# Graph network on one core: some pairs of edge tiles are fetched row by row by SyncE and ScalarE instead of by GpSimd's gather

### What does this kernel compute?

```python
ew = edge_attr @ edge_w + edge_b                       # (E, 256), the same in every layer
inv_cnt = [1 / max(segment_sum(edge_type == i, dst), 1) for i in range(3)]
for l in range(3):
    residual = x
    msg = relu(x[src] * ew)                            # gather one row per edge
    out = 0
    for i in range(3):
        h = segment_sum(msg * (edge_type == i), dst) * inv_cnt[i]
        out += h @ weights[l, i]
    x = residual + relu(out + x @ roots[l] + biases[l])
result = layernorm(x_in + x)
```

### What does the change do?

The ring has 14 slots instead of 20, and six slots of the same size (`xr`) form three buffers for one pair each. Per layer five, six and six pairs are fetched by SyncE with one DMA per row, alternating between two of the buffers, its rows spread evenly over the steps of the layer. In the second and third layer ScalarE fetches three more pairs each into the third buffer, two or three rows per step behind its other work. The row numbers of these pairs are loaded into SBUF once (`rown`); each engine reads eight of them at a time into registers, and each DMA takes its row of x at the address in a register. GpSimd leaves these pairs out. The multiply, ReLU and collect of such a pair are the same, on the other buffer.

```diff
-    XR, SR, TR, AR = 20, 8, 3, 6
+    XR, SR, TR, AR = 14, 8, 3, 6
...
     AHEAD = 6
+    LEAD = 8
+
+    def spread(n, begin):
+
+        return [begin + (NP - 7 - LEAD - begin) * (i + 1) // n + LEAD for i in range(n)]
+
+    sync_from = [12, 2, 2]
+    by_sync = [spread(n, a) for n, a in zip((5, 6, 6), sync_from)]
+    by_act = [[], [100, 228, 352], [100, 228, 352]]
...
+        xr = sb("xr", [128, 2 * 3, D])
+        rown = sb("rown", [128, 128], I32)
...
+        in_ring = [l * NP + q for l in range(L) for q in range(NP) if q not in by_row[l]]
+        ring_place = {Q: i for i, Q in enumerate(in_ring)}
...
+        def rows_of(Q):
+
+            l, q = divmod(Q, NP)
+            if q in by_sync[l]:
+                c = 2 * (sync_pair(l, by_sync[l].index(q)) % 2)
+                return xr[:, c:c + 2, :]
+            if q in by_act[l]:
+                return xr[:, 4:6, :]
+            c = 2 * ring_place[Q] % XR
+            return xg[:, c:c + 2, :]
...
+            def fetch_rows(l, q):
+                a, n = sync_from[l], len(by_sync[l])
+                todo = [min(256 * n, max(0, 256 * n * (p - a) // (NP - 7 - LEAD - a))) for p in (q, q + 1)]
+                for r in range(*todo):
+                    i, m = divmod(r, 256)
+                    u = sync_pair(l, i)
+                    p = 2 * pairs.index(by_sync[l][i]) + m // 128
+                    if u == 0 and m == 0:
+                        eng.wait_ge(s_rn, 16 * len(pairs))
+                    if u >= 2 and m == 0:
+                        eng.wait_ge(s_sc, collected_pair(u - 2))
+                    if m % 8 == 0:
+                        _, vals = nc.values_load_multi_w_load_instructions(
+                            rown[p:p + 1, m % 128:m % 128 + 8], engines=[mybir.EngineType.SP], min_val=0, max_val=N - 1,
+                            skip_runtime_bounds_check_because="a source is a node's number")
+                        numbers.update({m + j: v for j, v in enumerate(vals)})
+                    eng.dma_start(xr[m % 128:m % 128 + 1, 2 * (u % 2) + m // 128, :],
+                                  xs[l][bass.ds(numbers.pop(m), 1), :]).then_inc(s_row[l][u % 2], 16)
...
@@ gpsimd
             def gather(l, j):
-                n = l * NT + j
-                if n >= XR:
-                    eng.wait_ge(s_sc, 2 * ((n - XR) // 2 + 1))
+                G = ring_place[l * NP + j // 2]
+                c = 2 * G + j % 2
+                if c >= XR:
+                    eng.wait_ge(s_sc, 2 * (in_ring[G - XR // 2] + 1))
...
                     for j in range(2 * AHEAD, NT):
-                        gather(l, j)
+                        if j // 2 not in by_row[l]:
+                            gather(l, j)
...
@@ scalar
+            def fetch_rows(l, q):
+                for i, p in enumerate(by_act[l]):
+                    begin = by_act[l][i - 1] + 4 if i else 8
+                    todo = [256 * min(p - LEAD - begin, max(0, w - begin)) // (p - LEAD - begin) for w in (q, q + 1)]
+                    for m in range(*todo):
...
+                        eng.dma_start(xr[m % 128:m % 128 + 1, 4 + m // 128, :],
+                                      xs[l][bass.ds(numbers.pop(m), 1), :]).then_inc(s_rowa[l], 16)
...
                             for k in starting(q, 14):
                                 norm(k)
+                        fetch_rows(l, q)
```

More of the change, by code:

```diff
@@ L209, in gnn_program @@
         s_g = sems("s_g", XR)
+        s_rn = sem("s_rn")
+        s_row = [sems(f"s_row{l}_", 2) for l in range(L)]
+        s_rowa = sems("s_rowa", L)
         s_e, s_m, s_r, s_S, s_sc, s_acc = (sem(n) for n in ("s_e", "s_m", "s_r", "s_S", "s_sc", "s_acc"))
@@ L253, in attrs, with sync_pair, tile_rows, wait_rows @@
             return 16 * (g // 3 + 1) + (16 if g % 3 == short % 3 and g >= short else 0)
+        by_row = [sorted(by_sync[l] + by_act[l]) for l in range(L)]
+        in_ring = [l * NP + q for l in range(L) for q in range(NP) if q not in by_row[l]]
+        ring_place = {Q: i for i, Q in enumerate(in_ring)}
+        assert all(AHEAD <= p < NP - 1 and p // 2 != short for p in sum(by_row, []))
+        assert all(len(set(p)) == len(p) for p in by_row)
+        def sync_pair(l, i):
+            return sum(len(p) for p in by_sync[:l]) + i
+        def rows_of(Q):
[7 more added lines that the diff above has]
+            return xg[:, c:c + 2, :]
+        def tile_rows(n):
+            return rows_of(n // 2)[:, n % 2, :]
+        def wait_rows(eng, n):
+            l, q = divmod(n // 2, NP)
+            if q in by_sync[l]:
+                i = by_sync[l].index(q)
+                eng.wait_ge(s_row[l][sync_pair(l, i) % 2], 16 * 256 * (i // 2 + 1))
+            elif q in by_act[l]:
+                eng.wait_ge(s_rowa[l], 16 * 256 * (by_act[l].index(q) + 1))
+            else:
+                c = 2 * ring_place[n // 2] + n % 2
+                eng.wait_ge(s_g[c % XR], 16 * (c // XR + 1))
         def starting(q, lag):
@@ L606, in _, with load_row_numbers, collected_pair @@
             eng.dma_start(idx[:, 0:2], src_t[:, 0:2]).then_inc(s_src, 16)
+            pairs = sorted(set(sum(by_row, [])))
+            def load_row_numbers():
+                for i, p in enumerate(pairs):
+                    a = 128 * tile(2 * p)
+                    eng.dma_start(rown[2 * i:2 * i + 2, :], src[a:a + 256].rearrange("(q p) -> q p", q=2)).then_inc(s_rn, 16)
+            numbers = {}
+            def fetch_rows(l, q):
[16 more added lines that the diff above has]
+                                  xs[l][bass.ds(numbers.pop(m), 1), :]).then_inc(s_row[l][u % 2], 16)
+            def collected_pair(u):
+                l = max(k for k in range(L) if sync_pair(k, 0) <= u)
+                return 2 * (l * NP + by_sync[l][u - sync_pair(l, 0)] + 1)
             def load_sources(l):
@@ L640, in fast @@
                                 load_x0(1)
+                        if l == 0 and q == 0:
+                            load_row_numbers()
                         if l == 0 and q in (1, 3, 5, 7):
@@ L700, in gather @@
                 eng.indirect_dma_start(
-                    out=xg[:, n % XR, :], out_offset=None, in_=rows_in,
-                    in_offset=bass.IndirectOffsetOnAxis(ap=rows_at, axis=0)).then_inc(s_g[n % XR], 16)
+                    out=xg[:, c % XR, :], out_offset=None, in_=rows_in,
+                    in_offset=bass.IndirectOffsetOnAxis(ap=rows_at, axis=0)).then_inc(s_g[c % XR], 16)
             eng.wait_ge(s_src0, 32)
@@ L775, in norm @@
                                bias=nm[0:n, par, :]).then_inc(s_no, 1)
+            pairs = sorted(set(sum(by_row, [])))
+            numbers = {}
+            def fetch_rows(l, q):
[3 more added lines that the diff above has]
+                    for m in range(*todo):
+                        at_p = 2 * pairs.index(p) + m // 128
+                        if i == 0 and m == 0:
+                            eng.wait_ge(s_rn, 16 * len(pairs))
+                            for w in range(TB):
+                                eng.wait_ge(s_xo[w], 16 * uses(l, w, TB, NB))
+                        if m == 0 and i:
+                            eng.wait_ge(s_sc, 2 * (l * NP + by_act[l][i - 1] + 1))
+                        elif m == 0 and l > 1:
+                            eng.wait_ge(s_sc, 2 * ((l - 1) * NP + by_act[l - 1][-1] + 1))
+                        if m % 8 == 0:
+                            _, vals = nc.values_load_multi_w_load_instructions(
+                                rown[at_p:at_p + 1, m % 128:m % 128 + 8], engines=[mybir.EngineType.Activation], min_val=0,
+                                max_val=N - 1, skip_runtime_bounds_check_because="a source is a node's number")
+                            numbers.update({m + j: v for j, v in enumerate(vals)})
+                        eng.dma_start(xr[m % 128:m % 128 + 1, 4 + m // 128, :],
+                                      xs[l][bass.ds(numbers.pop(m), 1), :]).then_inc(s_rowa[l], 16)
             def fast():
@@ L782, in fast @@
                             eng.wait_ge(s_m1, l + 1)
-                            v = xg[:, (2 * Q) % XR, :]
+                            v = tile_rows(2 * Q)
                             eng.activation(v, v, ACT.Relu).then_inc(s_r1, 1)
                             eng.wait_ge(s_m, Q + 1)
-                            v = xg[:, (2 * Q + 1) % XR, :]
+                            v = tile_rows(2 * Q + 1)
                             eng.activation(v, v, ACT.Relu).then_inc(s_r, 1)
@@ L789, in fast @@
                             eng.wait_ge(s_m, Q + 1)
-                            v = xg[:, (2 * Q) % XR:(2 * Q) % XR + 2, :]
+                            v = rows_of(Q)
                             eng.activation(v, v, ACT.Relu).then_inc(s_r, 1)
@@ L911, in collect @@
                         last = eng.matmul(sums_bank(l, q, i)[:, 192 * i + 96 * h:192 * i + 96 * h + 96],
-                                          xg[:, n % XR, 128 * h:128 * h + 128], S[:, slot(l, 2 * q + i), :],
```

(13 more changed lines are left out.)

### What did one profiled run look like?

The page is one execution under the profiler, slowest core; times in us unless marked ns, Lnnn a source line. Parts: engine busy times, 40 slices in busy tenths (PEclk is TensorE's granted clock), DMA queues, the critical chain, the costliest instruction groups (busy, mean ns, idle before and its releaser), DMA issues.

```text
span 3567.3 us, 59909 instructions
## 1 busy us (share of the span) xinstructions
PE 2816.8 (79%) x18436; PEld 2593.5 (73%) x18436; DVE 2150.5 (60%) x6028; ACT 1295.4 (36%) x2738; POOL 2221.9 (62%) x2364
## 2 busy tenths in 40 slices
PE   6788788888888777787777878877777777777877
PEld 5677777777777677777677777777777777777777
DVE  5666666666666555555555555555565666665566
ACT  4555565555555322222222222222222222222222
POOL 6666666666666466666666666656666666666664
PEclk9999999999999889889988988988888898898898
DMA  5555554555455444444444444444444444444443
GB/s 149 132 135 135 139 138 132 139 138 143 133 137 142 113 134 125 129 130 129 125 132 126 131 127 132 130 127 131 124 125 131 128 128 129 131 127 128 128 129 99
DMA packets 334989, 465.42 MB, mean 130 GB/s; under 512 B 158995, under 2 KB 221646, under 8 KB 334670
## 3 DMA queue, kind: packets, MB, share of 16 engines
q0 software_dynamic: 112608, 307.65, 30.6%
q1 hardware_dynamic: 221244, 153.70, 15.5%
q10 hardware_dynamic: 818, 0.18, 0.0%
HBM read 403.94 MB, written 57.36 MB: 129 GB/s over the span
## 4 chain that ended last, share of the span: by engine, by line
PE 64%; issue 16%; DVE 8%; another core or an unknown queue 7%; ACT 3%; DVEq 2%; DMA 0%; ACTq 0%
PE bank L911 31%; PE bank L867 15%; PE bank L961 14%; DVE acc L1138 4%; PE bank L846 2%; DVE t L1155 1%; DVE xg L1300 1%; ACT oh_a L812 1%; ACT at L753 1%; DVEq L1274 1%; PE bank L936 1%; PE bank L903 1%; DVEq L1138 1%; ACT xg L791 1%
## 5 line engine op out<-in xcount | busy, mean ns | idle before, releaser
L700 POOL DMA_INDIRECT xg<-x,idx x1540 | 1456.0, 945 | 858.1 <-issue 363.9
L911 PE MATMUL bank<-S,xg 128*128 128x96 f32 x9384 | 1439.9, 303 | 350.0 <-issue 178.1
L911 PEld LDWEIGHTS bank<-S,xg 128*128 128x128 f32 x9384 | 1305.9, 215 | 415.7 <-issue 374.2
L791 ACT ACTIVATE xg<-xg 128x512 f32<-128x512 f32 x1170 | 736.7, 630 | 2030.0 <-DVE xg L1300 1117.6
L1138 DVE TENSOR_TENSOR acc<-acc,bank 128x192 f32 x2346 | 814.5, 347 | 626.0 <-PE bank L911 382.2
L1300 DVE TENSOR_TENSOR xg<-xg,bank 128x512 f32<-128x512 f32 x1170 | 799.6, 683 | 633.0 <-remote 288.0
L867 PE MATMUL bank<-wsb,at 128*128 128x256 f32 x4692 | 980.9, 335 | 210.7 <-issue 139.5
L700 POOL DMA_INDIRECT xg<-in_x_dram,idx x782 | 740.7, 947 | 444.8 <-PE bank L911 208.8
L867 PEld LDWEIGHTS bank<-wsb,at 128*128 128x128 f32 x4692 | 745.4, 212 | 290.6 <-issue 202.6
L961 PE MATMUL bank<-W,acc 128*128 128x256 f32 (+1 forms) x1764 | 513.5, 415 | 2.6 <-issue 1.5
L961 PEld LDWEIGHTS bank<-W,acc 128*128 128x128 f32 (+1 forms) x1764 | 387.0, 258 | 7.9 <-issue 1.7
(11 more groups left out here) (75 smaller groups left out, 786.8 us busy)
## 6 DMA issues: line engine op xcount, KB each, us to landing
at<-attr_t SPq DMA_DIRECT2D x390, 128.0 KB
attr_t<-at SPq DMA_DIRECT2D x195, 128.0 KB
xg<-x,idx POOLq DMA_INDIRECT x1540
xg<-in_x_dram,idx POOLq DMA_INDIRECT x782
hs<-in_edge_attr_dram SPq DMA_DIRECT2D x194, 64.0 KB
x<-t SPq DMA_DIRECT2D x96, 128.0 KB
xblk<-x SPq DMA_DIRECT2D x96, 128.0 KB
y<-t SPq DMA_DIRECT2D x94, 128.0 KB
```

The lines of the kernel that those rows point to most:

```text
L700: eng.indirect_dma_start(out=xg[:, n % XR, :], out_offset=None, in_=rows_in, in_offset=bass.IndirectOffsetOnAxis(ap=rows_at, axis=0)).then ...
L791: eng.activation(v, v, ACT.Relu).then_inc(s_r, 1)
L911: last = eng.matmul(sums_bank(l, q, i)[:, 192 * i + 96 * h:192 * i + 96 * h + 96], xg[:, n % XR, 128 * h:128 * h + 128], S[:, slot(l, 2 * ...
```

### How fast was the old version?

| | before |
|---|---|
| time, median of 3 runs | 3566.95 us (3561.63 to 3569.16) |
| profiled execution: time, span | 3569.07 us, 3567.3 us |
| TensorE busy (matmul) | 2816.8 us, 79% |
| VectorE busy | 2150.5 us, 60% |
| ScalarE busy | 1295.4 us, 36% |
| GpSimd busy | 2221.9 us, 62% |
| granted TensorE clock, mean | 0.899 of full |
| DMA | 465.42 MB, 130 GB/s |

### What was expected?

The prediction took GpSimd's gather issue as the bound, 2346 x 1.488 = 3491 us. Removing 46 gathers saves 68 us, 3567 - 68 = 3499 us; about 10 us taken back for late ReLUs and shorter lead gives 3509 us, range 3475 to 3575 us.

### Did it help?

The kernel now needs 11.6% more time.

The changed kernel takes 3981.22 us (median of 8 runs, 3973.39 to 3997.46), the kernel before 3569.71 us beside it (8 runs). The ratio is 1.1163, 95% interval 1.1139 to 1.1186: 412 us slower, where 58 us faster than the first time of before (3567 us) was forecast.

The account below looks back on a forecast made before the run.

Parts of the forecast that it names:

- SyncE computes nothing and has about 0.75 us for each of its rows: On SyncE, which issues the one-row transfers: it was taken to have room for them, about 0.75 us per row.
- GpSimd's gathers set the pace, 46 x 1.488 = 68 us to gain: On GpSimd: issuing 2346 gathers at 1.488 us fills nearly the whole span, so taking 46 away gains at best 68 us.
- The stop between groups of gathers: On GpSimd's timeline: an extra stop of about 1.7 us every 8.8 to 8.9 us, giving 1.488 us per gather.
- A smaller ring costs a little of the lead: Ring of 7 pairs instead of 10: still covers some 20 us; about 10 us taken back with late ReLUs.
- late ReLUs: On ScalarE, whose row issues sit behind the ReLU TensorE waits for: about 10 us taken back together with the shorter lead.
- The way to the other side: ScalarE's issues between two ReLUs delay the last two layers' pairs: 117 us less 68 us gained, 3616 us; slower given 0.18.

### Why was the prediction wrong?

The main cause of the measured outcome: SyncE issues its DMAs one after another in the program's order, and 4352 row fetches at 0.69 us each fill its queue, so that the attribute loads behind them are issued late and the whole pipeline runs at SyncE's pace. SyncE's waits fell from 2726 to 134 us in a span of 3985 us, TensorE came to wait 630 us for the attribute tile, and with the row fetches of SyncE but none of ScalarE the kernel took 1.098 times the time before, where the whole change took 1.116. With as many rows from addresses fixed in the program, that is without the register loads and the address arithmetic, it took 1.003.

**The step that failed** is the sentence that SyncE computes nothing and has about 0.75 us for each of its rows. It named room and set no price against it, so that SyncE's issues entered the sum at nothing, and the room was too large. No working stands with the 0.75 us; the whole span gives 3567 / 4352 = 0.82 us. SyncE had work of its own, 841 us outside its waits in the kernel before, so that the room was (3567 - 841) / 4352 = 0.63 us per row. The price, worked out from SyncE's totals after the change, is 0.69 us: 0.40 us for an undisturbed row with two register instructions and the issue, 0.10 us for its share of a 0.78 us load of eight numbers, and the rest in stops of about 0.70 us. 841 + 4352 x 0.69 = 3844 us is more than the whole span before, and an engine that only issues had become the longest one. The stops decide it: at the undisturbed 0.40 + 0.10 = 0.50 us the sum is 841 + 4352 x 0.50 = 3017 us, which leaves room. The kernel before held the first half of this sum: the waits of SyncE's queue, which could have been read as they were read for GpSimd.

Of DMAs issued from several engines, the Trainium skill ("DMA: Bandwidth & Descriptors", section "Issuing engines are not separate DMA queues") says that this saves only the sequencer's time, "which is usually small relative to the DMA itself". For these rows the trace differs, and the measurement decides: SyncE spends 0.69 us on each 1 KB row, while a packet of its queue keeps a DMA engine busy for 0.04 us on average (230000 packets in 14.1% of 16 engines' 3985 us). The same page of the Trainium skill (section "Latency and other measured facts") puts a floor of about 600 ns under `tensor_load`. The median of 784 ns for SyncE's load of eight row numbers agrees with it; the shortest record, 3 ns, does not.

**GpSimd's gathers set the pace, 46 x 1.488 = 68 us to gain.** The direction was right, the size too large: on a ring of 14 slots, with the 23 pairs left out by GpSimd and fetched by nobody, the kernel gained 49.7 us over the same ring with all gathers, 1.08 us per gather, and that includes 6 MB less to move. That this kernel came to 0.982 of the time before, 66 us below it and close to the forecast's 68 us, is luck: 17 us of it come from the smaller ring, for which a loss was allowed. The stop between groups of gathers stayed, 1.3 to 1.9 us long, at 1.50 us per gather. Before the change the stops shown lie 8.90 to 8.95 us apart, not 8.8 to 8.9; the 1.488 us per gather comes out. What makes the stop no run shows, and why a saved gather brings 1.08 us and not 1.50 stays open.

**A smaller ring costs a little of the lead.** It cost nothing: with 14 slots and nothing else the kernel took 0.995 of the time before. The 10 us taken back for this and for late ReLUs have no run that shows them.

**The way to the other side was looked for on the wrong engine.** The prediction feared ScalarE's issues between two ReLUs, at 117 us less the gain, 3616 us in all. With ScalarE's row fetches but none of SyncE the kernel took 1.0002 of the time before. That is 18 us worse than the ring of 14 slots with nothing else and eats the gain of its 12 gathers, but SyncE's rows were the loss. In the first layer, where ScalarE fetches nothing, the gather that waits for the layer's last store came at 1323 us with the whole change instead of 1228 us.

**What stays open.** Fetching 2, 3 and 3 pairs by SyncE instead of 5, 6 and 6 left its queue 939 us of waits and TensorE's wait for the attribute tile at 0.5 us, and still lost 1.1% against the ring of 14 slots alone. Each of these fewer rows took 0.88 us of SyncE, more than the 0.67 us that each of the 4352 took without ScalarE's rows, so the price is not a constant of the row. Rows issued in bursts may delay single loads or gathers; no run isolated this. Nor does a run show what the stops of 0.70 us are, or whether they come with register instructions or with the longer instruction stream.

### What carries over to other kernels?

An engine that only issues DMAs has a budget like any other: take its span less its waits, add the new issues at their full price with register loads and address arithmetic, and compare the sum with the span before moving work to it. An undisturbed price is not enough: here 0.50 us per row would have left room, and the 0.69 us with its stops did not. Work that is moved off a bottleneck into an in-order queue delays everything behind it in that queue, so look at what else the queue carries and who waits for it. Where the address of a small DMA comes from a register, price the registers and not only the transfer: here the register work, with the stops beside it, made the difference between 1.098 and 1.003.

### What did the runs show of the hardware?

- A one-row DMA with its address in a register takes SyncE 0.40 us undisturbed; with a fixed address the issues follow each other at 2.50 / 8 = 0.31 us. A load of eight registers from SBUF takes 0.78 us (median).
- SyncE's instruction stream has stretches in which every one to three instructions take about 0.70 us (as at 2007 to 2011 us in the changed kernel), register operations with a median of 37 ns among them.
- A ring of 14 slots instead of 20 made the kernel 0.5% faster (0.9936 to 0.9970). What gains there stays open.
